# Moving SBUF buffers of a gated cross-attention and low-rank feed-forward kernel to other start addresses

## The chip, the cores and the metric

The kernel runs on the 8 cores of one Trainium2 chip, each core on its own 4 of the 32 batches, with no traffic between cores. The metric is the device time of the slowest core in microseconds (us). Times of one profiled execution are read from its trace.

## The reference

Per core `x` is 256 tokens (4 batches of 64) by 512 features, `ctx` is 4 by 64 by 128.

```
x = x + tanh(g_xattn) * xattn(layernorm(x), ctx)      # 64-channel attention, Wq Wk Wv Wskip
x = x + tanh(g_ffn)   * ffn(layernorm(x))
ffn(x):  scores = x @ Wr.T            # 64 experts, the best 16 get softmax gates G, the others 0
         h   = einsum('nd,krd->nkr', x, A)            # rank 16: 64 * 16 = 1024 hidden columns
         out = einsum('nkr,kdr->nd', h * G, B) * 2
```

## The kernel before

All instructions are written out by hand for each engine, with semaphores between the engines; each engine works its own list from top to bottom. The 256 tokens are two tiles of 128 (`t` = 0, 1).

The attention part comes first (some 21 us). Its matrices are plain float32, which TensorE takes in several passes per product (a `MATMUL` row of the trace is one pass). Short runs of matmuls on constant ones (`keep_busy`, L895) fill waits of TensorE.

The feed-forward part is what the change names. Its operands are split into a high and a low half of type float32r, which TensorE takes in one pass, and each product is the sum of three: high by high, low by high, high by low.
- `hidden` (L842 to L872) makes the 1024 hidden columns in 4 groups `g`. Weights (the operand that is loaded into the array) are 128-column blocks of `a_hi` or `a_lo`, the moving operand is 256 columns of `xft_hi` or `xft_lo`: 96 matmuls, on L856, L861 and L870.
- `score` (L818) makes the expert scores with weights `wr_hl`: 8 matmuls on L826. They are turned on L833, VectorE finds the gates (L587 to L614), and `turn_gates` (L836) transposes them on TensorE (L839), in the list behind the first third of group 2 of `hidden`.
- ScalarE copies the turned gates (`gates_t`, L427), VectorE multiplies each finished group by them (`multiply`, L620), ScalarE rounds the result to `hgt_hi` (L431), and VectorE forms the rest `hgt_lo` (`low_hg`, L626).
- `project_first` (L874) and `project_last` (L886) multiply by B, for tile 0 and tile 1, through `split_product` (L716 to L718). Weights are 128-column blocks of `hgt_hi` or `hgt_lo`, the moving operand is 512 columns (tile 0: 24 matmuls) or 256 columns (tile 1: 48 matmuls) of `b_hi` or `b_lo`. The block `j` of `project_first` waits for `hgt_lo` of group `j // 2` (L877) and for its `b_lo`, which VectorE (L636, L640) and GpSimd (L296) make.
- `finish` (L643) adds the residual on VectorE and SyncE stores the result.

SBUF buffers are laid one behind the other in the order of the calls of `sb` (L49), each on the next multiple of 32 bytes. The first, `qkc_sb`, starts at byte 16,512 of each partition, which is 129 times 128. From the sizes this gives the starts below, as the rest by 128; every block of weights or moving columns within these buffers begins at a multiple of 512 bytes from the start, so the rest is that of every block.

| buffers | role in TensorE | before | after |
|---|---|---|---|
| `a_hi`, `a_lo` | weights of `hidden` | 32 | 64 |
| `xft_hi`, `xft_lo` | moving operand of `hidden`, `score` | 0 | 0 |
| `wr_hl` | weights of `score` | 32 | 0 |
| `hgt_hi`, `hgt_lo` | weights of the projections | 0 | 64 |
| `b_hi`, `b_lo` | moving operand of the projections | 32 | 0 |
| `a_raw`, `b_raw`, `ident` | sources of the splits, identity | 32 | 0 |

Of the kernel before, what the change touches and what calls it, by code (L numbers as in the profile page):

```python
# [6 lines left out]
F32 = mybir.dt.float32  # L7
F32R = mybir.dt.float32r
# [5 lines left out]
P = 128  # L14
CORES = 8
EPS = 1e-5
REPLACED = -3.0e38
FFN_SCALING = 32.0 / 16
COLUMNS_COPIED = 13


def build_program(batches, C, N, M, K, RANK):

    TILES = batches * C // P
    CHUNKS = N // P
    HALVES = CHUNKS // 2
    KR = K * RANK
    KR_CHUNKS = KR // P
    GROUPS = KR_CHUNKS // 2
    TOK = TILES * P  # L30
    TOP = 8

    nc = bass.Bass("TRN2", target_bir_lowering=False)  # L33
# [12 lines left out]

    stack = ExitStack()

    def sb(name, shape, dt=F32):  # L49
        return stack.enter_context(nc.sbuf_tensor(name, shape, dt))  # L50

    def per_tile(name, shape, dt=F32):
        return [sb(f"{name}{t}", shape, dt) for t in range(TILES)]
# [6 lines left out]


    qkc = sb("qkc_sb", [P, 2 * C + M])
    wq, wk = (qkc[:, n * C:(n + 1) * C] for n in range(2))
    ctx_last = sb("ctx_sb", [P, M])
    ctx = [qkc[:, 2 * C:2 * C + M], ctx_last[:]]
    vs = sb("vs_sb", [P, 2 * P + 2])
# [2 lines left out]
    wr_raw = sb("wr_raw", [P, CHUNKS, K])  # L69
    wr_hl = sb("wr_hl", [P, CHUNKS, 2, K], F32R)  # L70
    a_raw = sb("a_raw", [P, GROUPS, CHUNKS, 2 * P])
    a_hi = sb("a_hi", [P, GROUPS, CHUNKS, 2 * P], F32R)
    a_lo = sb("a_lo", [P, GROUPS, CHUNKS, 2 * P], F32R)
    b_raw = sb("b_raw", [P, KR_CHUNKS, N])
    b_hi = sb("b_hi", [P, KR_CHUNKS, N], F32R)
    b_lo = sb("b_lo", [P, KR_CHUNKS, N], F32R)
    ident = sb("ident", [P, P])
    tanh_g = sb("tanh_g", [P, 2])
    table_warm = sb("table_warm", [P, 1])
    copied_zero = sb("copied_zero", [P, COLUMNS_COPIED])  # L80
    qk_product = sb("qk_product", [P, C])
# [26 lines left out]
    square_sum = per_tile("square_sum", [P, 1])  # L108
    variance = per_tile("variance", [P, 1])
    rstd_f = per_tile("rstd_f", [P, 1])  # L110
    xft_hi = sb("xft_hi", [P, CHUNKS, TOK], F32R)
    xft_lo = sb("xft_lo", [P, CHUNKS, TOK], F32R)
    score_t = sb("score_t", [P, TOK])
    scores_both = sb("scores", [P, TILES * K])
    scores = [scores_both[:, t * K:(t + 1) * K] for t in range(TILES)]
# [6 lines left out]
    gate_factor = per_tile("gate_factor", [P, 1])  # L122
    gates = per_tile("gates", [P, 2, K])
    gates_t = sb("gates_t", [P, TOK])
    hgt_hi = sb("hgt_hi", [P, KR_CHUNKS, TOK], F32R)
    hgt_lo = sb("hgt_lo", [P, KR_CHUNKS, TOK], F32R)
    result = per_tile("result", [P, N])

    bank = [stack.enter_context(nc.psum_tensor(f"bank{n}", [P, 512], F32)) for n in range(8)]
# [110 lines left out]
    with stack, nc.Block() as block:  # L240
# [249 lines left out]
        def _(dve):  # L490
            nc.vector.memset(g_bd[:], 0.0).then_inc(zeroed, 1)
            for n in range(COLUMNS_COPIED):
                nc.vector.tensor_copy(copied_zero[:, n:n + 1], nc.const_aps.tensor(0.0, (P, 1), F32))
# [72 lines left out]
            def scale_gates(t):  # L566
                if t == 0:
                    dve.wait_ge(tanh_made, 1)
                dve.wait_ge(ln2_step[t], 2)
                nc.vector.tensor_scalar(gate_factor[t][:], rstd_f[t][:], tanh_g[:, 1:2], FFN_SCALING, ALU.mult, ALU.mult).then_inc(ln2_step[t], 1)  # L570

# [445 lines left out]
```

## Time and profile before

| what | us |
|---|---|
| three runs | 50.78, 50.83, 49.57 |
| the profiled execution | 49.46 |
| its span on the slowest core | 47.9 |
| TensorE busy | 42.9 |
| VectorE, ScalarE, GpSimd busy | 29.1, 27.3, 19.3 |

The time of an execution holds some 1.6 us around the span from the first to the last instruction. A busy TensorE is one with a matmul under way; since matmuls overlap in the pipeline, the pace is read from the starts of successive rows, not from their durations.

### The profile page before, as it was taken

Reading aid. Unit: us, or ns where it says so; the run is one execution under the profiler, and the core shown is the slowest. Engines: PE = TensorE matmul, PEld = TensorE weight load, DVE = VectorE, ACT = ScalarE, POOL = GpSimd, SP = SyncE. Lnnn points to the kernel's source line nnn. Section 1 sums busy time; section 2 is a strip of 40 time slices with the busy share of each in tenths; the row PEclk is TensorE's granted clock in tenths of the full one; section 3 lists DMA queues with packets and bytes.
Section 4 is the critical chain, followed back from the end, with each engine's and each line's share of the span. In section 5 each row is a group of like instructions: output and inputs, shape, how many; then the busy total and the mean of one; then the engine's idle time right before and its main releaser. Section 6 shows DMA issues by size and latency. Waiting matters only on the chain.

```text
span 47.9 us, 1202 instructions; the slowest of 8 cores (46.8 to 47.9 us)
## 1 busy us (share of the span) xinstructions
PE 42.9 (90%) x335; PEld 37.1 (77%) x335; DVE 29.1 (61%) x105; ACT 27.3 (57%) x78; POOL 19.3 (40%) x30
## 2 busy tenths in 40 slices
PE   0999985999997999899999999999999999999700
PEld 1997765887864555679999999999888889999500
DVE  0803326999697693995879995999998206030110
ACT  0093260499999998589999999699941000000000
POOL 2300040031959487072589999204997000000000
PEclk9999999999999999999999999999999999999999
DMA  0289878999999999510000000000000000603002
GB/s 0 27 268 211 147 187 262 342 372 318 338 325 335 328 284 338 205 62 0 0 0 0 0 0 14 0 0 0 7 7 0 0 14 0 217 2 109 0 17 92
DMA packets 3031, 5.79 MB, mean 121 GB/s; under 512 B 336, under 2 KB 1872, under 8 KB 3024
## 3 DMA queue, kind: packets, MB, share of 16 engines
q1 hardware_dynamic: 2592, 5.31, 36.1%
q10 hardware_dynamic: 432, 0.39, 2.4%
q8 instruction: 3, 0.05, 0.4%
q14 instruction: 4, 0.03, 0.2%
HBM read 5.18 MB, written 0.52 MB: 119 GB/s over the span
## 4 chain that ended last, share of the span: by engine, by line
PE 71%; DMA 8%; DVE 8%; issue 4%; POOL 1%; ACTq 1%; DVEq 0%; POOLq 0%
DMA x_sb<-x 8%; PE bank L856 8%; PE bank L718 8%; PE bank L861 8%; PE bank L870 8%; PE bank L717 8%; PE bank L716 8%; PE bank L799 5%; PE bank L736 4%; PE bank L750 2%; PE bank L762 2%; PE bank L826 2%; PE bank L808 2%; DVE prob_t L532 2%; DVE minus_max L514 1%
## 5 line engine op out<-in xcount | busy, mean ns | idle before, releaser
L718 PE MATMUL bank<-b_hi,hgt_lo 128*128 128x256 f32 (+1 forms) x24 | 7.7, 320 | 0.0
L717 PE MATMUL bank<-b_lo,hgt_hi 128*128 128x256 f32 (+1 forms) x24 | 7.7, 319 | 0.0
L716 PE MATMUL bank<-b_hi,hgt_hi 128*128 128x256 f32 (+1 forms) x24 | 7.7, 319 | 0.0
L895 PE MATMUL bank<-const-bfloat16-1.0 128*128 128x128 bf16 x67 | 6.5, 265 | 1.1 <-PEq L33 1.1
L895 PEld LDWEIGHTS bank<-const-bfloat16-1.0 128*128 128x128 bf16 x67 | 5.7, 122 | 1.5 <-issue 1.2
L351 ACT ACTIVATE prob<-bank,minus_max 128x128 f32<-128x128 f32 x16 | 5.2, 402 | 2.2 <-DVE minus_max L514 2.2
L645 DVE TENSOR_TENSOR result<-bank,signed_x 128x256 f32<-128x256 f32 x4 | 1.6, 422 | 6.7 <-PE bank L718 6.7
L292 POOL TENSOR_TENSOR a_lo<-a_raw,a_hi 128x512 fp32r<-128x512 f32 x4 | 5.1, 1292 | 0.0
L296 POOL TENSOR_TENSOR b_lo<-b_raw,b_hi 128x512 fp32r<-128x512 f32 x3 | 3.8, 1298 | 2.7 <-ACT b_hi L345 2.7
L716 PEld LDWEIGHTS bank<-b_hi,hgt_hi 128*128 128x128 f32 x24 | 4.5, 189 | 0.4
L718 PEld LDWEIGHTS bank<-b_hi,hgt_lo 128*128 128x128 f32 x24 | 4.5, 188 | 0.4
L717 PEld LDWEIGHTS bank<-b_lo,hgt_hi 128*128 128x128 f32 x24 | 4.5, 188 | 0.4
L856 PE MATMUL bank<-xft_hi,a_hi 128*128 128x256 f32 x32 | 4.7, 283 | 0.0
L870 PE MATMUL bank<-xft_hi,a_lo 128*128 128x256 f32 x32 | 4.7, 283 | 0.0
L861 PE MATMUL bank<-xft_lo,a_hi 128*128 128x256 f32 x32 | 4.5, 283 | 0.0
L275 POOL TENSOR_TENSOR rstd<-mean_var,minus_half 128x1 f32<-128x1 f32 x2 | 1.1, 550 | 8.1 <-DVE mean_var L506 8.1
L856 PEld LDWEIGHTS bank<-xft_hi,a_hi 128*128 128x128 f32 x32 | 4.1, 188 | 0.2 <-issue 0.2
L285 POOL TENSOR_TENSOR prob_n<-prob,prob_rec 128x256 f32<-128x256 f32 x6 | 3.6, 612 | 1.6 <-DVE prob_rec L526 1.5
L345 ACT ACTIVATE b_hi<-b_raw 128x1024 fp32r<-128x1024 f32 x4 | 4.2, 1049 | 0.0
L870 PEld LDWEIGHTS bank<-xft_hi,a_lo 128*128 128x128 f32 x32 | 4.1, 188 | 0.0
L861 PEld LDWEIGHTS bank<-xft_lo,a_hi 128*128 128x128 f32 x32 | 4.1, 188 | 0.0
L301 POOL TENSOR_TENSOR a_lo<-a_raw,a_hi 128x512 fp32r<-128x512 f32 x2 | 2.6, 1286 | 2.5 <-DVE xf L557 1.7
(103 smaller groups left out, 85.0 us busy)
## 6 DMA issues: line engine op xcount, KB each, us to landing
b_raw<-b SPq DMA_DIRECT2D x4, 512.0 KB, 11.9
a_raw<-a SPq DMA_DIRECT2D x3, 512.0 KB, 9.3
a_raw<-a SPq DMA_DIRECT2D x2, 256.0 KB, 7.1
out<-result SPq DMA_DIRECT2D x4, 128.0 KB, 1.8
x_sb<-x ACTq DMA_DIRECT2D x3, 128.0 KB, 4.0
vs_sb<-vs SPq DMA_DIRECT2D x1, 129.0 KB, 5.7
qkc_sb<-qkc SPq DMA_DIRECT2D x1, 128.0 KB, 3.0
x_sb<-x SPq DMA_DIRECT2D x1, 128.0 KB, 5.6
```

The lines of the kernel that those rows point to most:

```text
L285: nc.gpsimd.tensor_tensor(unit(prob_n[t], t, u), unit(prob[t], t, u), unit(prob_rec[t], t, u).unsqueeze(2).to_broadcast([P, 2, M]), ALU.mu ...
L292: nc.gpsimd.tensor_tensor(a_lo[:, g, chunks], a_raw[:, g, chunks], a_hi[:, g, chunks].bitcast(F32), ALU.subtract).then_inc(a_lo_made, 1)
L296: nc.gpsimd.tensor_tensor(b_lo[:, j], b_raw[:, j], b_hi[:, j].bitcast(F32), ALU.subtract).then_inc(b_lo_made, 1)
L345: nc.scalar.activation(b_hi[:, own], b_raw[:, own], ACT.Copy).then_inc(b_hi_made, 1)
L351: w = nc.scalar.activation(unit(prob[t], t, u)[:, i], ps_e[t][u][:, i * M:(i + 1) * M], ACT.Exp, bias=unit(minus_max[t], t, u)[:, i:i + 1] ...
L716: nc.tensor.matmul(dst, hi_l, hi_r, start=start, stop=False)
L717: nc.tensor.matmul(dst, hi_l, lo_r, start=False, stop=False)
L718: return nc.tensor.matmul(dst, lo_l, hi_r, start=False, stop=stop)
L856: nc.tensor.matmul(dst, a_hi[:, g, c, own], xft_hi[:, c], start=n == 0 and c == 0, stop=False)
L861: nc.tensor.matmul(dst, a_hi[:, g, c, own], xft_lo[:, c], start=False, stop=False)
L870: w = nc.tensor.matmul(dst, a_lo[:, g, c, own], xft_hi[:, c], start=False, stop=n == 1 and c == CHUNKS - 1)
L895: nc.tensor.matmul(unused[:, 0:P], ones, ones, start=True, stop=True)
```

## The change

`sb` gets an offset. It keeps count of the bytes used, and ahead of a buffer it lays an unused buffer that fills up to the next multiple of 128 bytes, or to 64 bytes beyond one for `a_hi`, `a_lo`, `hgt_hi` and `hgt_lo`. No instruction is added, taken away, moved or given another shape.

```diff
+LINE = 128
+WEIGHT_OFFSET = 64
+MOVING_OFFSET = 0
-    def sb(name, shape, dt=F32):
+    used = 0
+
+    def sb(name, shape, dt=F32, offset=0):
+        nonlocal used
+        gap = (offset - used) % LINE
+        if gap:
+            stack.enter_context(nc.sbuf_tensor(f"gap_before_{name}", [P, gap // 4], F32))
+        size = 4 * int(np.prod(shape[1:]))
+        used += gap + -(-size // 32) * 32
         return stack.enter_context(nc.sbuf_tensor(name, shape, dt))
...
-    a_hi = sb("a_hi", [P, GROUPS, CHUNKS, 2 * P], F32R)
-    a_lo = sb("a_lo", [P, GROUPS, CHUNKS, 2 * P], F32R)
+    a_hi = sb("a_hi", [P, GROUPS, CHUNKS, 2 * P], F32R, WEIGHT_OFFSET)
+    a_lo = sb("a_lo", [P, GROUPS, CHUNKS, 2 * P], F32R, WEIGHT_OFFSET)
...
-    b_hi = sb("b_hi", [P, KR_CHUNKS, N], F32R)
-    b_lo = sb("b_lo", [P, KR_CHUNKS, N], F32R)
+    b_hi = sb("b_hi", [P, KR_CHUNKS, N], F32R, MOVING_OFFSET)
+    b_lo = sb("b_lo", [P, KR_CHUNKS, N], F32R, MOVING_OFFSET)
...
-    xft_hi = sb("xft_hi", [P, CHUNKS, TOK], F32R)
-    xft_lo = sb("xft_lo", [P, CHUNKS, TOK], F32R)
+    xft_hi = sb("xft_hi", [P, CHUNKS, TOK], F32R, MOVING_OFFSET)
+    xft_lo = sb("xft_lo", [P, CHUNKS, TOK], F32R, MOVING_OFFSET)
...
-    hgt_hi = sb("hgt_hi", [P, KR_CHUNKS, TOK], F32R)
-    hgt_lo = sb("hgt_lo", [P, KR_CHUNKS, TOK], F32R)
+    hgt_hi = sb("hgt_hi", [P, KR_CHUNKS, TOK], F32R, WEIGHT_OFFSET)
+    hgt_lo = sb("hgt_lo", [P, KR_CHUNKS, TOK], F32R, WEIGHT_OFFSET)
```

## Rows read from the trace of the kernel before

**Rows 1.** The page: span, busy time of the engines, chain that ended last by engine.

```profile
span 47.9 us, 1202 instructions; the slowest of 8 cores (46.8 to 47.9 us)
...
PE 42.9 (90%) x335; PEld 37.1 (77%) x335; DVE 29.1 (61%) x105; ACT 27.3 (57%) x78; POOL 19.3 (40%) x30
...
PE 71%; DMA 8%; DVE 8%; issue 4%; POOL 1%; ACTq 1%; DVEq 0%; POOLq 0%
```

**Rows 2.** Busy time by stretch, core 1: clock, DMA share and GB/s last.

```profile
22.00:24.00 2.00, 2.00 (x20) 2.00 (x19) 1.28 (x3) 1.91 (x6) 0.67 (x2) 1.00 0.00 0
30.00:32.00 2.00, 2.00 (x20) 2.00 (x19) 2.00 (x4) 1.59 (x4) 0.25 (x1) 1.00 0.00 0
36.00:38.00 2.00, 2.00 (x11) 1.58 (x10) 1.29 (x2) 0.08 (x1) 0.79 (x1) 1.00 0.00 0
42.00:44.00 2.00, 2.00 (x20) 2.00 (x18) 0.42 (x1) 0.00 (x0) 0.00 (x0) 1.00 0.08 29
```

**Rows 3.** Chain that ended last, in order: start us, us, what.

```profile
11.59 0.23 PE bank L895 x4
...
28.96 0.22 PE bank L839 x2
...
30.13 0.95 PE bank L870 x8
...
33.91 0.23 PE bank L716
...
39.53 0.12 PE bank L716
...
45.11 0.13 PE bank L718
```

**Rows 4.** TensorE's timeline, core 1, two neighbouring float32 groups: start, us.

```profile
8.22 1.46 PE L736 MATMUL bank<-g_bd,xn 128*128 128x256 f32 x6
9.52 0.27 PE L723 MATMUL bank<-vs_sb,qkc_sb 128*128 128x128 f32 x1
```

**Rows 5.** TensorE's timeline, core 5: first and last of `project_last` (48).

```profile
38.82 0.28 PE L716 MATMUL bank<-b_hi,hgt_hi 128*128 128x256 f32 x1
...
44.34 0.28 PE L718 MATMUL bank<-b_hi,hgt_lo 128*128 128x256 f32 x1
```

**Rows 6.** Weight loads by line and shape: busy us, mean ns of one.

```profile
L716 PEld LDWEIGHTS bank<-b_hi,hgt_hi 128*128 128x128 f32 x24 | 4.5, 189 | 0.4
...
L856 PEld LDWEIGHTS bank<-xft_hi,a_hi 128*128 128x128 f32 x32 | 4.1, 188 | 0.2 <-issue 0.2
```

**Rows 7.** VectorE's timeline, core 1: scores, gates, the multiply and split chain.

```profile
23.41 0.42 DVE L574 COPY score_t<-bank 128x256 f32<-128x256 f32 x1 [0.20 <-PE bank L826]
...
27.98 0.73 DVE L614 TENSOR_SCALAR gates<-bank,gate_rec,gate_factor 128x128 f32<-128x128 f32 x2
...
29.90 1.30 DVE L620 TENSOR_TENSOR bank<-bank,gates_t 128x512 f32<-128x512 f32 x2 [0.59 <-ACT gates_t L427]
...
35.30 0.68 DVE L626 TENSOR_TENSOR hgt_lo<-bank,hgt_hi 128x512 fp32r<-128x512 f32 x1
36.18 0.69 DVE L626 TENSOR_TENSOR hgt_lo<-bank,hgt_hi 128x512 fp32r<-128x512 f32 x1 [0.21 <-ACT hgt_hi L431]
36.79 0.68 DVE L640 TENSOR_TENSOR b_lo<-b_raw,b_hi 128x512 fp32r<-128x512 f32 x1
```

**Rows 8.** ScalarE's timeline, core 1: last split of A, gates.

```profile
23.74 1.99 ACT L334 ACTIVATE a_hi<-a_raw 128x1024 fp32r<-128x1024 f32 x2
25.82 0.73 ACT L423 ACTIVATE bank<-scores,minus_top,rstd_f 128x64 f32<-128x64 f32 x2
...
29.44 0.36 ACT L427 ACTIVATE gates_t<-bank 128x256 f32<-128x256 f32 x1
```

**Rows 9.** TensorE's timeline, core 1: the turned gates, block `j` = 4 of `project_first`.

```profile
28.80 0.38 PE L839 MATMUL bank<-ident,gates 128*128 128x128 f32 x2
...
36.56 0.40 PE L716 MATMUL bank<-b_hi,hgt_hi 128*128 128x512 f32 x1
```

**Rows 10.** GpSimd's timeline, core 1: its three blocks of `b_lo`.

```profile
32.98 3.81 POOL L296 TENSOR_TENSOR b_lo<-b_raw,b_hi 128x512 fp32r<-128x512 f32 x3 [2.73 <-ACT b_hi L345]
```

## The prediction

> **What bounds the kernel now.** I read the page first: the chain that ended last lies on TensorE for 71% of the span, and TensorE has a matmul under way for 42.9 of 47.9 us [rows 1]. Then the stretches: from 22 us on TensorE is busy in every microsecond, at a granted clock of 1.00, which is 2.4 GHz, whether three other engines work beside it (22 to 24 us) or none (42 to 44 us, where VectorE has 0.42 us of work and the DMA share is 0.08) [rows 2]. So the feed-forward part is TensorE's own pace, and anything that changes the pace changes the end.
>
> That pace is read from starts in the chain. From 30.13 to 33.91 us stand four groups of 8 matmuls of `hidden`: 3.78 / 32 = 0.1181 us for 256 columns. From 33.91 to 39.53 stand 24 of 512 columns: 0.2342 us each. From 39.53 to the start of the last, at 45.11, are 47 steps of 256 columns: 0.1187 us [rows 3]. One column a cycle at 2.4 GHz would be 0.1067 and 0.2133 us. The float32 passes of the attention part show what little comes on top: six passes of 256 columns take 9.52 - 8.22 = 1.30 us, 0.2167 us each [rows 4], and a pass of 128 columns, on L839, takes 0.11 us [rows 3]; twice the columns, twice the time, so such a pass spends two cycles (0.833 ns) on a column and 3 ns besides. With the same 3 ns the one-pass matmuls should take 0.1093 and 0.2165 us. They take 0.0088 to 0.0094 and 0.0177 more: some 8%, in float32r alone, which asks for a column every cycle. The ones matmuls, of two bytes a column, take 0.23 / 4 = 0.0575 us for 128 columns [rows 3], 0.001 over their floor by this view.
>
> **The change part by part.** No instruction changes, so the only cost or gain is what the new addresses do to memory accesses. The four operands are all that differ at full rate: the weights of `hidden` go from 32 bytes beyond their moving operand's residue to 64, those of the projections from 32 short of it to 64 beyond, those of `score` from 32 to 0.
>
> The excess is the term in question. `hidden` and `score`: 104 x 0.0088 = 0.92 us. `project_first`: 24 x 0.0177 = 0.42. `project_last`: 48 x 0.0094 = 0.45. Together 1.79 us, 3.6% of the profiled 49.46 us. No row shows these matmuls at another distance, so what the move does to the excess is bounded from both sides: it goes wholly (-1.79) or doubles (+1.79). I take that it goes, on three readings. It is absent where TensorE needs a column only every second cycle, so the cause is a supply that falls short at full rate, not the clock. It is there with all other engines and the DMA idle, so the partner is TensorE's own second read, the weight load: one is under way all the time in `hidden` and 79% of the time in `project_first` [rows 2], 188 ns each [rows 6]. And on core 5 the same 48 matmuls of `project_last` take 5.52 / 47 = 0.1174 us a step against 0.1187 on core 1 [rows 3, 5], at the same addresses: how the two streams meet in time matters, which is what addresses can change. Against it: a load is as long in both stages, yet the excess for 512 columns is twice that for 256, and swapping which operand sits at 32 and which at 0 leaves it at 0.1181 and 0.1187. That keeps my chance for it low.
>
> If the excess goes, not all of 1.79 us reaches the end, because other engines then are late. I follow TensorE through. By `turn_gates` it would be 60 matmuls ahead, 0.53 us (the first four wait for their chunks anyway), so at 28.27 instead of 28.80 us [rows 9]. But the second gates are made at 27.98 + 0.73 = 28.71 [rows 7], only 0.12 us ahead of the second transpose of the kernel before (28.80 + 0.11). VectorE's chain ahead of it moves up by no more than the 0.20 us that its copy of the scores waited for TensorE [rows 7]; the scores come some 14 x 0.0088 = 0.12 us earlier. I take 0.12 plus half of the 0.12 us in hand: 0.18 us is kept there, 0.35 lost to a new wait on L839. Behind it 40 matmuls of `hidden` give 0.35 us: `project_first` starts 0.53 us earlier. Its first 12 matmuls give 0.21, so block `j` = 4 is reached 0.74 us earlier, at 35.82. It needs `hgt_lo` of group 2, ready at 35.30 + 0.68 = 35.98 [rows 7]; that chain starts from `gates_t` on ScalarE at 29.44, whose work has run without a gap since the split of A ended at 25.73 [rows 8], so it moves by 0.05 us at most. TensorE waits till about 36.05: of the lead 36.56 - 36.05 = 0.5 is left. The last `hgt_lo` (36.87) and the last `b_lo` (37.47) are ready before blocks 6 and 7 come, at 37.35 and 38.0; GpSimd's blocks end at 36.79 [rows 10], and block 6, which needs the last of them, is later too. The second half of `project_first` gives 0.21 and `project_last` 0.45. Sum: 0.50 + 0.21 + 0.45 = 1.16 us, and 49.46 - 1.16 = 48.3 us.
>
> The other buffers go to multiples of 128 too. VectorE, ScalarE and GpSimd then read and write from other residues. I cost that at nothing, between a gain of 0.2 us (the copy's wait) and a loss of 0.3: VectorE's row of work between 29.90 and 37.47 is what would carry it, and it lies within 0.6 us of TensorE's need only at block 4 (36.56 - 35.98) [rows 7, 9]. Cover gone, each 0.1 us of it is 0.1 us at the end.
>
> **The rivals.** First, placement is not the cause: the excess belongs to the full-rate stream itself, and the time stays at 49.46. For it stand the proportion to columns and the indifference to swapped residues. The three runs alone spread from 49.57 to 50.83, and the profiled execution lies at their low end. The Trainium skill speaks for this one: "SBUF — State Buffer", section "Who interferes with whom", gives TensorE two read ports, one for the moving operand and one for the weight load, and lets it wait for nobody. By it no address would help, and the time would be 49.5 us. No row here shows the ports; the rows show a stream 8% short of its pace, for which that rule alone has no reason.
>
> Second, part of it goes. The distance of 32 may be half a conflict and 64 a smaller one: half the excess is 0.9 us, of which 0.3 is lost at the gates: 48.8 us.
>
> Third, it gets worse. Blocks that start on the same kind of line meet at every step where a distance of 32 met at some; then each 256 columns lose more than now. All 200 units of 256 columns (104 + 24 x 2 + 48) lie on the path, so 5 ns a unit is 1.0 us, and from there on the kernel is slower by 2%. A half more excess gives 50.4 us, twice the excess 51.3.
>
> Fourth, the gaps miss: the count of bytes would have to differ from where buffers really lie. It starts from a multiple of 128 and rounds to 32 as the buffers do, so I leave this 2%, with 49.46 us.
>
> **How the numbers follow.** The excess goes nearly whole: 0.40, at 48.3 us (47.6, if TensorE waits for nobody, to 48.6). Placement is no cause: 0.33, the gaps miss: 0.02, both 49.46. Part of it goes: 0.15, at 48.8. Worse: 0.10. About 2% is what a measurement of this kernel tells from no change, so the line is 48.47 below and 50.45 above. Of the first case 0.28 lies under the line and 0.12 above it, of the partial one 0.02 under: faster 0.30. Of the worse case 0.06 lies beyond 50.45: slower 0.06. The rest, 0.64, is within 2%. Both signs do not share the weight evenly: the range 47.6 to 49.9 takes in the first four cases and leaves out the worse one and the tails.
>
> **What would show it.** In the changed kernel's chain: steps of 0.109 us in `hidden` and `project_last` and 0.216 in `project_first` if the excess goes; 0.118, 0.234 and 0.119 if placement is no cause; more if it is worse. New waits of TensorE on VectorE's gates at L839 (0.3 us) and ahead of block 4 (0.2 us). The float32 passes of the attention part keep 0.217 and 0.109. The prediction is wrong if the steps stay, if they shrink and the time does not follow, or if VectorE's and GpSimd's rows grow by over 5% from their new addresses.

## The result and the profile after

The changed kernel takes 49.3 us (median of 22 runs, 48.88 to 50.74) where the kernel before takes 50.69 (22 runs, 49.31 to 52.71). In more than half the runs of before, and in fewer of the changed kernel, the time is some 1.5 us longer (in the changed kernel's such runs one or two cores are that much longer, at a granted clock of 1.00), so the medians lie further apart than the kernels do, and only the other runs are compared. They give a ratio of 0.9939, interval 0.9917 to 0.9961. That is a gain of 0.30 us, between 0.19 and 0.41. Forecast were 48.3 us, a gain of 1.16 from 49.46.

The profiled execution after took 49.66 us. Its slowest core, 5, got its input 0.5 us later than core 1 (its first product starts at 8.35 instead of 7.85), so core 1 is read here, as before. The page of the changed kernel: span, busy time, chain by engine; its numbers hardly differ from [rows 1].

```profile
span 48.1 us, 1202 instructions; the slowest of 8 cores (46.8 to 48.1 us)
...
PE 43.2 (90%) x335; PEld 37.1 (77%) x335; DVE 29.1 (61%) x105; ACT 27.3 (57%) x78; POOL 19.2 (40%) x30
...
PE 70%; DMA 10%; DVE 8%; issue 4%; POOL 1%; ACTq 1%; DVEq 0%; POOLq 0%
```

The chain of the changed kernel, core 1, answers to [rows 3]: start, us, what. All lines are 11 further down: L850 is the turned gates, L867, L872, L881 are `hidden`, L727 to L729 the projections.

```profile
29.05 0.22 PE bank L850 x2
...
30.21 0.94 PE bank L881 x8
31.16 0.94 PE bank L867 x8
...
33.99 0.23 PE bank L727
34.22 0.24 PE bank L728
...
39.59 0.12 PE bank L727
...
44.92 0.13 PE bank L729
```

The paces are worked out as they were before. `hidden`: (33.99 - 30.21) / 32 = 0.118 us. `project_first`: (39.59 - 33.99) / 24 = 0.2333. `project_last`: (44.92 - 39.59) / 47 = 0.1134, against 0.1187. Only the last has visibly moved. The pair of turned gates on L850 takes 0.22 us, as on L839: no new wait.

The same view of core 3, the end of `project_first` and of `project_last`, shows that not even that is the same on every core:

```profile
38.91 0.23 PE bank L729
...
44.68 0.13 PE bank L729
```

From 38.91 + 0.23 = 39.14 to 44.68 are 47 steps of 0.1179 us: another rhythm, at the same addresses. The float32 passes stay where they were [rows 4]. TensorE's timeline, core 1:

```profile
7.85 1.97 PE L747 MATMUL bank<-g_bd,xn 128*128 128x256 f32 x8 [0.83 <-DVE xn L521]
9.65 0.38 PE L734 MATMUL bank<-vs_sb,qkc_sb 128*128 128x128 f32 x2
```

(9.65 - 7.85) / 8 = 0.225 us with the step into the group; the steps inside are 0.2158.

Paces below are means of successive starts, in ns for one matmul, taken over every matmul of a stage and leaving out the steps into it. "Distance" is the start of the weights less the start of the moving operand, by 256 bytes (why by 256 is what the bench of distances by 256, below, answers).

| stage | distance before, after | pace before | pace after | saved, us |
|---|---|---|---|---|
| `hidden`, 96 x 256 columns | 32, 192 | 118.1 to 118.5 | 117.4 to 117.8 (core 3: 115.9) | 0.04 to 0.09 |
| `project_first`, 24 x 512 | 96, 64 | 234.1 | 233.4 | 0.02 |
| `project_last`, 48 x 256 | 96, 64 | 118.7 (cores 5, 6: 117.4) | 113.45 (core 3: 117.8) | 0.25 |

The sum is 0.31 to 0.36 us where `project_last` went from 118.7 to 113.45; on cores 3, 5 and 6 the steps shrank by 0.25 to 0.3 us. Both lie inside the measured 0.19 to 0.41.

### The profile page after: what moved, and what is told of

Same layout as the page of the kernel before. It is cut to its first block, busy times and chain, and to the rows that moved or that the text cites. A ratio compares the mean times of both kernels' runs of the same rounds, so it can differ in the third digit from the quotient of the medians.

```text
span 48.1 us, 1202 instructions; the slowest of 8 cores (46.8 to 48.1 us)
## 1 busy us (share of the span) xinstructions
PE 43.2 (90%) x335; PEld 37.1 (77%) x335; DVE 29.1 (61%) x105; ACT 27.3 (57%) x78; POOL 19.2 (40%) x30
## 4 chain that ended last, share of the span: by engine, by line
PE 70%; DMA 10%; DVE 8%; issue 4%; POOL 1%; ACTq 1%; DVEq 0%; POOLq 0%
DMA x_sb<-x 10%; PE bank L867 8%; PE bank L872 8%; PE bank L881 8%; PE bank L727 8%; PE bank L729 8%; PE bank L728 8%; PE bank L810 5%; PE bank L747 4%; PE bank L761 2%; PE bank L773 2%; PE bank L837 2%; PE bank L819 2%; DVE prob_t L543 2%; DVE minus_max L525 1%
## 5 line engine op out<-in xcount | busy, mean ns | idle before, releaser
L727 PE MATMUL bank<-b_hi,hgt_hi 128*128 128x256 f32 (+1 forms) x24 | 7.6, 316 | 0.0
L729 PE MATMUL bank<-b_hi,hgt_lo 128*128 128x256 f32 (+1 forms) x24 | 7.6, 316 | 0.0
L303 POOL TENSOR_TENSOR a_lo<-a_raw,a_hi 128x512 fp32r<-128x512 f32 x4 | 5.1, 1301 | 0.0
L727 PEld LDWEIGHTS bank<-b_hi,hgt_hi 128*128 128x128 f32 x24 | 4.5, 188 | 0.4
L729 PEld LDWEIGHTS bank<-b_hi,hgt_lo 128*128 128x128 f32 x24 | 4.5, 188 | 0.4
L881 PE MATMUL bank<-xft_hi,a_lo 128*128 128x256 f32 x32 | 4.7, 282 | 0.0
L867 PE MATMUL bank<-xft_hi,a_hi 128*128 128x256 f32 x32 | 4.6, 281 | 0.0
L872 PE MATMUL bank<-xft_lo,a_hi 128*128 128x256 f32 x32 | 4.5, 282 | 0.0
L867 PEld LDWEIGHTS bank<-xft_hi,a_hi 128*128 128x128 f32 x32 | 4.1, 188 | 0.2 <-issue 0.2
L881 PEld LDWEIGHTS bank<-xft_hi,a_lo 128*128 128x128 f32 x32 | 4.1, 188 | 0.0
L872 PEld LDWEIGHTS bank<-xft_lo,a_hi 128*128 128x128 f32 x32 | 4.0, 188 | 0.0
L510 DVE BATCH_NORM_STATS2 stats<-x_sb 128x6 f32<-128x256 f32 x4 | 1.6, 420 | 3.6 <-DMA x_sb<-x 3.6
```

The lines of the kernel that those rows point to most:

```text
L303: nc.gpsimd.tensor_tensor(a_lo[:, g, chunks], a_raw[:, g, chunks], a_hi[:, g, chunks].bitcast(F32), ALU.subtract).then_inc(a_lo_made, 1)
L727: nc.tensor.matmul(dst, hi_l, hi_r, start=start, stop=False)
L729: return nc.tensor.matmul(dst, lo_l, hi_r, start=False, stop=stop)
L867: nc.tensor.matmul(dst, a_hi[:, g, c, own], xft_hi[:, c], start=n == 0 and c == 0, stop=False)
L872: nc.tensor.matmul(dst, a_hi[:, g, c, own], xft_lo[:, c], start=False, stop=False)
L881: w = nc.tensor.matmul(dst, a_lo[:, g, c, own], xft_hi[:, c], start=False, stop=n == 1 and c == CHUNKS - 1)
```

## The experiments

The theory on record said that the excess over the float32 floor is a meeting of the moving stream with the weight load, and goes with the right distance. Its rivals were that the stream itself is slow, and that other buffers' moves carry the gain. "Bench" kernels run the kernel before and then, behind its last projection, runs of matmuls of one kind on its own buffers; their total time means nothing, and only the steps inside a run are read.

**Distances by 128, on a bench** (`map_residues`). 20 runs of 24 matmuls of 256 columns and 4 runs of 12 of 512, each with its own pair of starts:

```diff
+            for i in range(24):
+                nc.tensor.matmul(bank[3][0:128, 0:256], flat(a_hi)[:, i % 31 * 128 + 16:i % 31 * 128 + 144], flat(b_hi)[:, i % 15 * 256 + 24:i % 15 * 256 + 280], start=True, stop=True)
...
```

> The kernel before with 24 blocks of extra float32r matmuls behind its last one: weights cut from a_hi, moving columns from b_hi, at chosen rests by 128 bytes; 24 matmuls of 256 columns a block (20 blocks), 12 of 512 (4 blocks). The added products are thrown away. Distance theory (the excess is set by the weights' rest less the moving operand's): blocks of the same distance have the same pace whatever the single rests are, 118 ns at distance 32, about 113 at 64 and another value at 0. Own-rest theory (the excess is set by where the moving operand alone starts): the pace follows the moving operand's rest and not the weights'. Chance theory (the pace is one of several locked rhythms that a stage falls into by its timing): paces differ as much between cores at one pair of rests as between pairs of rests. With 512 columns all three expect 2 to 4 ns less spread per matmul than twice that of 256.

TensorE's timeline, core 0, three of the runs with the moving operand at rest 0 (start, us, matmuls) and weights at 48, 64 and 80:

```profile
53.77 3.00 PE L982 MATMUL bank<-b_hi,a_hi 128*128 128x256 f32 x24
56.61 2.88 PE L984 MATMUL bank<-b_hi,a_hi 128*128 128x256 f32 x24
59.34 2.96 PE L986 MATMUL bank<-b_hi,a_hi 128*128 128x256 f32 x24
```

The second run takes 59.34 - 56.61 = 2.73 us, 0.1138 us a step, the first 2.84, 0.1183. With weights at 0, 16, 32, ... 112: 120.0, 120.0, 120.1, 118.2, 113.3, 116.65, 116.9, 119.9 ns by the means; the cores agree within 0.1, save core 2 in the first two runs (119.4 and 118.3). So distance alone, with nothing else going on, moves the pace by 7 ns: that placement is no cause is refuted. But the least is 113.3, not 109.3, and 512 columns take 226.7 to 233.3, never 216.5. And runs whose distance agrees by 128 don't agree in pace (32 by 128 gave 120.1 with the moving operand at 0 and 118.2 with it at 32), so something was still missorted.

**Shorter loads, and zeros** (`map_loads`). The same bench with weight blocks of 128, 64 or 32 columns, and with all operands zero.

> The kernel before with extra blocks behind its last matmul, products thrown away: moving 256, 512 and 128 columns of b_hi at rest 0 by weights of 128, 64 and 32 columns of a_hi at rest 32, three of them at rest 64 too, and three blocks in which both operands are zeros. Theory that the weight load is the partner: fewer weight columns make a shorter load and less excess, at 256 columns from 9 ns (128 columns) to about 5 (64) and 2 (32), and zeros change nothing. Rival that the full-rate stream is short of its pace by itself: 118 ns at 256 and 234 at 512 columns, whatever the weight columns. Rival that the array's power holds the pace: zeros give 109 and 216 ns.

At one pair of starts 256 moving columns take 120.1 ns with 128 weight columns, 116.7 with 64 and 117.1 with 32: a shorter load helps. 512 columns take 233.3, 231.1, 233.3: it hardly helps there. 128 columns take 111.7, 60.0 and 60.0: with 128 weight columns the load is the longer of the two. Zeros give 118.2, 113.3 and 233.2, the same as data at those starts, so what the operands hold makes no difference.

**All weights at 0** (`weights_at_0`). The changed kernel with one number undone:

```diff
-WEIGHT_OFFSET = 64
+WEIGHT_OFFSET = 0
```

> The changed kernel with the feed-forward weights at multiples of 128 bytes too, so every buffer at rest 0. Distance theory: hidden and both projections share a distance of 0 and so differ from the changed kernel (117.4, 233.4, 113.4 ns) all three, the time by 0.2 us or more either way. If only the moving operand's rest of 0 counts, the paces and the time are those of the changed kernel, ratio to the kernel before 0.994.

Measured: 49.42, 49.48, 50.71 and 50.87 us, against a median of 49.55 for the kernel before (49.20 to 51.18); too few runs for an interval. The chain, core 1:

```profile
30.20 0.96 PE bank L881 x8
31.16 0.96 PE bank L867 x8
32.12 0.96 PE bank L872 x8
```

Eight matmuls of `hidden` take 0.96 us, 119.7 ns each by the means, 0.15 us more over the 96 than before; `project_last` takes 119.8 and `project_first`, the other way, 227.9 ns. Aligning everything is no gain; 256 and 512 columns want different distances.

**The projections alone** (`projections_alone`). `a_hi`, `a_lo` and `wr_hl` back at rest 32 by 128.

```diff
-    a_hi = sb("a_hi", [P, GROUPS, CHUNKS, 2 * P], F32R, WEIGHT_OFFSET)
+    a_hi = sb("a_hi", [P, GROUPS, CHUNKS, 2 * P], F32R, 32)
...
```

> The changed kernel with a_hi, a_lo and wr_hl back at rest 32, as in the kernel before; everything else as changed. Hidden should go back to 118.3 ns, the projections keep 233.4 and 113.4 ns. If the gain is the projections', some 0.25 us of the 0.3 us stay: ratio 0.995. If it lies elsewhere (other engines' buffers, starts), the ratio comes out at 1.000.

Ratio 0.9995 (0.9966 to 1.0024). `project_last` had its 113.4 ns on six cores (117.8 on cores 3 and 4), but `hidden`, meant to be as before, was slower, 119.9 ns: its distance had come to be 160 instead of 32. The run separates nothing, but with the bench it gave the next theory: the period is 256 bytes.

**Distances by 256, on a bench** (`map_distance_256`). All eight distances twice, the second time in another order and with a matmul of another width ahead of each run; 512 columns once; some again with both starts moved by 128.

> The kernel before with extra blocks behind its last matmul, their products thrown away: weights from a_hi, moving columns from b_hi at a multiple of 256 bytes, and the weights 0, 32, 64, 96, 128, 160, 192 and 224 bytes beyond one. 24 matmuls of 256 columns a block, twice over: once in that order and once in another order with one matmul of another width ahead of each block; then 12 of 512 columns for each; then some blocks again with the moving columns 128 bytes further. Theory (the distance of the two operands by 256 bytes sets the pace, and at some distances two rhythms are possible): the same distance gives the same pace in every pass (0: 120, 32: 118.2, 96: 118.6, 160: 120, 224: 116.9 ns), save for 64 and 192, which come out at 113.3 or 117.7, whichever the step ahead of them leads into; 512 columns 227 at 0 and 228.9 to 234 elsewhere. Rival (the distance by 128 bytes is all): 128 as 0, 160 as 32, 192 as 64, 224 as 96. Rival (the order of the blocks decides): the second pass differs from the first at most distances.

TensorE's timeline, core 0: 256 columns at distances 0, 32, 64, 96, then 512 columns at 0, 32, 64:

```profile
44.50 3.04 PE L976 MATMUL bank<-b_hi,a_hi 128*128 128x256 f32 x24
47.38 3.00 PE L978 MATMUL bank<-b_hi,a_hi 128*128 128x256 f32 x24
50.22 2.90 PE L980 MATMUL bank<-b_hi,a_hi 128*128 128x256 f32 x24
52.96 3.04 PE L982 MATMUL bank<-b_hi,a_hi 128*128 128x256 f32 x24
...
90.74 2.90 PE L1016 MATMUL bank<-b_hi,a_hi 128*128 128x512 f32 x12
93.47 2.95 PE L1018 MATMUL bank<-b_hi,a_hi 128*128 128x512 f32 x12
96.27 2.96 PE L1020 MATMUL bank<-b_hi,a_hi 128*128 128x512 f32 x12
```

2.88, 2.84 and 2.74 us for 24 matmuls of 256 columns; 2.73 and 2.80 for 12 of 512. The means of core 0:

| distance | 0 | 32 | 64 | 96 | 128 | 160 | 192 | 224 |
|---|---|---|---|---|---|---|---|---|
| 256 columns | 120.0 | 118.3 | 113.5 | 120.0 | 118.4 | 119.8 | 117.8 | 117.8 |
| again, other order | 119.3 | 118.5 | 114.2 | 117.4 | 118.7 | 119.5 | 117.8 | 116.7 |
| 512 columns | 226.7 | 233.4 | 233.7 | 234.3 | 231.7 | 233.3 | 228.9 | 233.1 |

With both starts moved by 128, 256 columns take 119.9 at 0, 117.7 and 117.9 at 192, and at 64 once 117.8 and once 114.0; 512 columns take 227.1, 233.3 and 230.0 at 0, 64, 192. So the distance by 256 sorts the paces, and the operands' own rests don't; at 64 there are two values (in the first pass core 2 had 117.8 too), which a later experiment takes up. Distance 96, the projections' before, gave two values here too, 120.0 and 117.4; the cores of before had two, 118.7 and 117.4 [rows 3, 5]. At 224 the passes differ as well. Nor is the period 512: at 64, moving both starts changed the distance itself by 256, and 512 columns took 233.3 where they had taken 233.7. So a distance allows one, two or three paces, and the order of the runs has a part in which of them comes.

**Everything by 256** (`line_256`).

```diff
-LINE = 128
+LINE = 256
```

Now `hidden` is at 64 as well, instead of 192.

> The changed kernel with multiples of 256 bytes in place of 128, so that the weights lie 64 bytes beyond the moving operand by 256 in hidden as in the projections (as changed, hidden is at 192). Theory of distance by 256: projections unchanged (233.4 and 113.4 ns); hidden at 113.4 if it finds the quick rhythm (0.4 us less: ratio 0.986) or 117.7 as before (ratio 0.994). Theory of distance by 128: nothing changes, ratio 0.994.

Ratio 0.9939 (0.9894 to 0.9985): no more than the change itself. The chain, core 3:

```profile
28.44 0.36 PE bank L850 x2
28.80 0.92 PE bank L872 x8
29.72 0.91 PE bank L881 x8
...
33.34 0.23 PE bank L727
```

Eight matmuls of `hidden` take 0.91 us, 114 to 116 ns by the means of the cores; `project_last` kept 113.6 ns on six of them and had 117.8 on cores 2 and 6. But the turned gates now take 0.36 us instead of 0.22. That is the wait that had been forecast for the change: TensorE reaches them early and VectorE is still at them. In the means, 0.11 us of it is new, out of some 60 x 4 ns = 0.24 us won ahead of it.

**Each tile at its own distance** (`split_tiles`). As above, and the two tiles of `hgt` get a gap between them, so that `project_first` is at 0 (best for 512 columns) and `project_last` at 64.

```diff
-    hgt_hi = sb("hgt_hi", [P, KR_CHUNKS, TOK], F32R, WEIGHT_OFFSET)
+    hgt_hi = sb("hgt_hi", [P, KR_CHUNKS, TOK + 64], F32R, 0)
...
+    def last(ap, j):
+        return ap[:, j, P + 16:2 * P + 16]
```

> The same with hgt_hi and hgt_lo laid out so that tile 0's blocks start at a distance of 0 from b (by 256) and tile 1's at 64, by a gap between the halves: the best distance that the maps show for 512 columns and for 256. project_first should go from 233.4 to about 227.5 ns (24 matmuls, 0.14 us less), project_last stay at 113.4; ratio some 0.003 below that of the run with multiples of 256. If the pace goes by the weights' own place, project_first stays at 233.

Ratio 0.9924 (0.9863 to 0.9985). `project_first` fell to 227.7 to 231.3 ns, but `project_last`, still at distance 64, ran at 117.8 on all cores instead of 113.4: what was won ahead of it was lost in it (47 x 4.3 ns = 0.2 us). That suggests that the quick rhythm depends on how the stage is entered; a bench below tests it.

**Gaps alone, and each half of the change alone** (`gaps_alone`, `projections_at_64`, `hidden_at_192`). Multiples of 256 with chosen distances: those of before, then with the projections' new one alone, then with the new one of `hidden` alone.

```diff
+LINE = 256
...
+    a_hi = sb("a_hi", [P, GROUPS, CHUNKS, 2 * P], F32R, 32)
...
+    hgt_hi = sb("hgt_hi", [P, KR_CHUNKS, TOK], F32R, 96)
```

(32, 96 in the first; 32, 64 in the second; 192, 96 in the third; `wr_hl` at 32, 32, 128.)

> The changed kernel with multiples of 256 bytes and the feed-forward operands put back to the distances of the kernel before (weights less moving operand by 256: hidden and score 32, projections 96). All other buffers move as far as in the change. Theory (distance alone): the paces of the kernel before come back, 118.3, 234.1 and 118.7 ns, ratio 1.000 within 0.002. Rival (part of the gain is the other buffers', read and written by VectorE, ScalarE, GpSimd and the DMAs): ratio 0.997 or less with those paces.

> The same, with the projections at 64 as in the change, hidden and score kept at 32 as before. Paces 118.3, 233.4 and 113.4 ns (117.8 on a core that misses the quick rhythm). The steps sum to 24 x 0.7 + 47 x 5.2 = 0.26 us less: ratio 0.995. The rival of the other buffers: the ratio of gaps_alone less 0.005.

> The same, with hidden at 192 as in the change and the projections kept at 96 as before (score at 128). Paces 117.5, 234.1 and 118.7 ns; the steps sum to 96 x 0.8 = 0.08 us less: ratio 0.998.

| kernel | ratio | interval | `hidden` | `project_first` | `project_last` |
|---|---|---|---|---|---|
| gaps alone | 1.0028 | 0.9984 to 1.0073 | 118.4 | 234.1 | 118.65 (two cores 117.4) |
| projections at 64 | 0.9970 | 0.9936 to 1.0004 | 118.2 | 233.2 | 113.5 |
| `hidden` at 192 | 1.0023 | 0.9989 to 1.0057 | 117.4 to 117.8 (one core 115.9) | 234.3 | 117.4 (one core 118.7) |

The chain of the second, core 1, first and last step of each projection:

```profile
33.67 0.23 PE bank L727
...
39.27 0.12 PE bank L727
...
44.60 0.13 PE bank L729
```

(44.60 - 39.27) / 47 = 0.1134. The paces follow the distances: with the old ones at new places every pace is an old one, so the move of the other buffers brings no gain in them. Only `project_last` at 96 changes without a change of its distance: 117.4 instead of 118.7 ns, on two cores of the first kernel and seven of the third, the two paces that the cores of before had. None of the three times can be told from the kernel before by its interval; it is the paces that say where the gain is, and the kernel with the projections alone has the large term. All three ratios came out 0.002 to 0.004 above what was expected of them, the third beyond its interval. They share their runs of before, so that may be chance, but a cost of the gaps themselves of 0.1 to 0.2 us is not excluded.

**What leads in, and two-byte operands** (`map_rhythm_bf16`). On a bench, 8 matmuls of 512 columns at one distance, none to two matmuls on ones, then 16 of 256 columns at distance 64 or 192; behind them the same widths on bfloat16 copies of real values, at four distances.

> The kernel before with extra blocks behind its last matmul, products thrown away. First 18 pairs: 8 matmuls of 512 columns at distance 0, 192 or 64, then none, one or two ones matmuls, then 16 of 256 columns at distance 64 or 192. If the rhythm is set by the step that leads in, the same distance gives 113.3 ns behind some leads and 117.8 behind others, alike on all cores; if by chance, cores differ. Then bfloat16 operands of real values, 256, 512 and 128 columns at distances of 0, 64, 128 and 192. If float32r's excess is the bytes asked for (4 a column), bfloat16 (2 a column) shows next to none: 109, 216 and 56 ns at every distance. If it is the rate of columns, bfloat16 shows the same: 113 to 120 and 227 to 234 ns.

TensorE's timeline, core 0. First 256 columns at distance 64 that follow 512 columns at 0, then 256 columns at 64 that follow 512 columns at 192 (the row behind each is where they end); then bfloat16:

```profile
47.07 2.05 PE L983 MATMUL bank<-b_hi,a_hi 128*128 128x256 f32 x16
48.96 2.00 PE L985 MATMUL bank<-b_hi,a_hi 128*128 128x512 f32 x8
...
69.93 1.98 PE L1011 MATMUL bank<-b_hi,a_hi 128*128 128x256 f32 x16
71.75 2.00 PE L1013 MATMUL bank<-b_hi,a_hi 128*128 128x512 f32 x8
...
113.77 1.92 PE L1066 MATMUL bank<-mb,wb 128*128 128x256 bf16 x16
115.52 1.91 PE L1068 MATMUL bank<-mb,wb 128*128 128x256 bf16 x16
...
122.92 2.32 PE L1076 MATMUL bank<-mb,wb 128*128 128x512 bf16 x10
125.08 2.32 PE L1078 MATMUL bank<-mb,wb 128*128 128x512 bf16 x10
```

The same 16 matmuls at the same distance take 1.89 us in the first case and 1.82 in the second, 117.8 and 113.3 ns by the means, and so on all eight cores. At distance 192 the same two values come: behind a lead at 192 it is 117.8 on all cores, with two matmuls on ones between them 113.3 on all. So there are two rhythms, and the step that leads in chooses, though not always alike: behind a lead at 0 and two matmuls on ones, five cores ran 192 at 113.3 and three at 117.8, and so it was with 64 behind a lead at 192 and two matmuls on ones. Core 3 of the changed kernel and all cores of the split tiles had shown the slower one. In bfloat16 there is one value at all four distances: (115.52 - 113.77) / 16 = 0.1094 us, (125.08 - 122.92) / 10 = 0.216, and 55.9 ns for 128 columns. That is the floor which the prediction had drawn from float32's passes, 0.1093 and 0.2165.

**The best of all** (`best_layout`), beside the changed kernel again on the same chip (`as_changed`, no edit). Multiples of 256, `hidden` and `score` at 64, tile 0 of `hgt` at 192 and tile 1 at 64, so that the lead-in is the quick one:

```diff
+LINE = 256
...
+    hgt_hi = sb("hgt_hi", [P, KR_CHUNKS, TOK + 64], F32R, 192)
...
+    def last(ap, j):
+        return ap[:, j, P + 32:2 * P + 32]
```

> The changed kernel laid out by the maps: multiples of 256 bytes; a_hi, a_lo and wr_hl 64 beyond (hidden and score at distance 64); hgt with a gap between the halves of the tokens, tile 0's blocks at distance 192 from b and tile 1's at 64, as 512 columns at 192 led into 113.3 ns for 256 columns at 64 on every core. Paces expected: hidden 114 to 116 ns with a wait of some 0.1 us at the turned gates, project_first 228.8 (as changed 233.4), project_last 113.4 ns. Against the change as it is, 24 x 4.6 = 0.11 us less in project_first and 0.1 to 0.15 less ahead of it: ratio to the kernel before 0.988 to 0.990. If the rhythms fall otherwise in the kernel than in the map, project_last shows 117.8 and the ratio is 0.993.

> The changed kernel as it is, beside the layout by the maps on the same chip: ratio to the kernel before 0.994, paces 117.4 to 117.8, 233.4 and 113.4 ns.

Ratios to the kernel before: 0.9911 (0.9874 to 0.9948) and 0.9921 (0.9884 to 0.9958). The two can't be told apart. The chain of the best layout, core 1:

```profile
28.21 0.35 PE bank L856 x2
...
31.31 0.91 PE bank L878 x8
32.22 0.91 PE bank L887 x8
33.13 0.23 PE bank L733
...
38.64 0.12 PE bank L733
...
43.97 0.13 PE bank L735
```

`hidden` at 0.91 us for eight, `project_first` at (38.64 - 33.13) / 24 = 0.2296, `project_last` at (43.97 - 38.64) / 47 = 0.1134: all three are quicker than before on this core. But on six cores the gates are waited for (0.35 instead of 0.22 us), three cores of eight fall into the slower rhythm in `project_last`, and two need some 250 ns in `project_first`, in a stretch of lower granted clock. Busy time by stretch (granted clock third from the end), core 5 of these two, then core 1:

```profile
34.00:37.00 3.00, 3.00 (x14) 2.47 (x13) 2.79 (x5) 1.00 (x2) 2.40 (x2) 0.81 0.02 5
34.00:37.00 3.00, 3.00 (x15) 2.38 (x14) 2.67 (x5) 0.80 (x2) 2.22 (x2) 1.00 0.01 3
```

On core 5 the granted clock was 1.00 from 30 to 33 us, with TensorE busy throughout, and 0.81 from 34 to 37 us; 24 matmuls at 250 instead of 229.5 ns are 0.5 us. A mean clock of 0.979 to 0.986 on some cores came in five of the six runs of this layout, in one of six of the changed kernel beside it and in none of the changed kernel's first 22. So on cores 4 and 5 the clock took back more than the layout had won there; what brought it down is not shown.

**Short loads at four distances** (`map_short_loads`). Weights of 32 and 64 columns at 0, 64, 128, 192.

> The kernel before with extra blocks behind its last matmul, products thrown away: weights of 32 and of 64 columns, moving 256, 512 and 128 columns, at distances of 0, 64, 128 and 192. Theory that the distance works through the weight load and the rest of the excess is the stream's own: with 32 columns the paces hardly depend on the distance (within 1 ns at 256 columns) and still lie at 116 to 118, 229 to 234 and 60 ns. Theory that all of the excess is the load's: with 32 columns they fall near 110, 217 and 57 ns at some distance.

TensorE's timeline, core 0, 32 columns at 0 and 64 with 256 moving columns, then the first two with 512:

```profile
46.36 2.44 PE L976 MATMUL bank<-b_hi,a_hi 128*32 128x256 f32 x20
48.63 2.43 PE L978 MATMUL bank<-b_hi,a_hi 128*32 128x256 f32 x20
50.90 2.43 PE L980 MATMUL bank<-b_hi,a_hi 128*32 128x256 f32 x20
...
55.43 2.47 PE L984 MATMUL bank<-b_hi,a_hi 128*32 128x512 f32 x10
57.74 2.48 PE L986 MATMUL bank<-b_hi,a_hi 128*32 128x512 f32 x10
60.06 2.47 PE L988 MATMUL bank<-b_hi,a_hi 128*32 128x512 f32 x10
```

2.27 us for 20 both times: with 32 columns 113.4 ns at all four distances, where 128 weight columns gave 113.5 to 120.0; with 64 columns 113.3, save 116.7 at distance 128. (At distance 160 the earlier bench had 117.1 with 32 columns, so the dependence shrinks with the load and is not gone everywhere.) 512 columns take 229.6 to 232.1 with 32 weight columns and 227.9 to 231.6 with 64: at distance 0 that is more than the 226.7 with 128, so there a shorter load doesn't help. 128 columns take 60.0. No load tried, and no distance, brought float32r to bfloat16's pace.

## Why the prediction was wrong

**TensorE's pace bounds the end: right.** Chain and busy time hardly changed, and the 0.25 to 0.36 us by which the steps shrank is the measured gain within its interval.

**The excess is real and float32r's alone: right.** Bfloat16 at the same widths lies on the floor that the prediction had drawn (109.2 and 215.9 ns against 109.3 and 216.5).

**"I take that it goes": the step that failed.** The term was -1.79 us; it measured about -0.35. Two things were taken together in it. One part of the excess went with nothing that was tried: in float32r the best of any distance, rhythm or load is 113.3 ns for 256 columns, 226.7 for 512 and 60.0 for 128, some 4, 11 and 4 ns above bfloat16. Over the 152 matmuls of 256 columns and 24 of 512 that is 152 x 4.0 + 24 x 10.2 ns = 0.85 us of the 1.79. The first rival, that the excess belongs to the stream itself, had this half right. The other part, 0 to 7 ns a matmul, does come of the two operands' addresses, so the mechanism was right in kind; but it isn't a matter of one good distance. `hidden` came to 192 by 256 and kept all but 0.5 to 0.9 ns on seven cores. `project_first` kept all but 0.7, since at 512 columns distance 64 is no better than 96. Only `project_last` lost its part, 5.2 ns a step on five cores and 4.0 on two. That it came to 64 by 256 and `hidden` to 192 was luck, as the change counts by 128. The second rival, that part goes, came nearest: it put the part at half, and a fifth went.

**The three readings behind that step.** That two-cycle passes lack the excess speaks for a supply that falls short at four bytes a column, and bfloat16 at two bytes, with no excess, fits it; it did not show that the partner was wholly the load. That the load is the partner holds for the part that moves at 256 columns, where shorter loads make it smaller; at 512 columns they didn't. Core 5's other pace at the same addresses was well read as a matter of how the streams meet, but it is a second rhythm, and having two of them is what a placement alone can't settle. The counter-evidence that the prediction named deserved more weight: of the excess that doubled with the columns at an equal load, 4 ns at 256 and 10 at 512 stayed at every placement. Its other half misled: by 256 bytes the "swapped" residues are two distances, 32 and 96, whose paces happen to lie close.

**Port rule.** At equal instructions and with all other engines idle, the distance between the two operands alone moved 256 columns of float32r from 113.3 to 120.0 ns. The Trainium skill, "SBUF — State Buffer", section "Who interferes with whom", lets the two reads of TensorE go on independently and TensorE wait for nobody; the measurement decides against that for float32r with loads of 128 columns, while in bfloat16 none of four distances made a difference, as the rule has it. The Trainium skill, "TensorE: Matmul & The Clock Gate", section "Wait — 56ns, not 53.3ns?", puts one matmul at its columns over 2.4 GHz and some 2.5 ns: bfloat16 agrees (55.9, 109.2, 215.9), float32r does not in any run here (60.0, 113.3, 226.7 at best).

**New waits, 0.35 us at the gates and 0.2 ahead of block 4: not reached.** `hidden` gave 0.04 to 0.09 us instead of 0.92 on seven cores, less than the 0.12 us in hand. (That figure is mis-summed: 28.91 - 28.71 is 0.20; the forecast doesn't hang on it, as block 4 came out as the later bound.) In the kernels where `hidden` did speed up, the first of these waits came, at its place: 0.11 us of some 0.24. Ahead of block 4 nothing beyond 0.02 us came (a step of 251 instead of 227 ns on one core of the split tiles).

**Other buffers at nothing: right** within its interval (gaps alone 1.0028, 0.9984 to 1.0073), and the busy times of VectorE, ScalarE and GpSimd, 29.1, 27.3 and 19.2 us, did not grow.

**Open.** Why the stream's own part is 4 ns at 128 and at 256 columns but 11 at 512, why the period is 256 bytes, and what picks a rhythm besides the step that leads in, which didn't decide it on every core, is not settled. Nor is a gain of the best layout over the change, or what lowered its clock.

## What to carry to other kernels

In float32r at full rate, the distance by 256 bytes between weight block and moving block is worth up to 7 ns per 128x128 by 256 matmul, so measure all eight distances in runs on a bench, for each moving width, before choosing offsets; aligning both was among the worst for 256 columns and the best for 512. Before costing an excess as removable, run the same instruction at every distance and with a shorter load: what stays at all of them is not the edit's to win. And put one stage's gain against the next wait, since here the first 0.1 us of a quicker `hidden` was already all the slack that VectorE's gates left.

## What the runs showed of the hardware that had not been expected

- Two fixed rhythms for one stream of float32r matmuls at the same addresses: 113.3 or 117.8 ns for 256 columns at distances 64 and 192, on one core kept over all 47 steps of a stage (113.4 on core 1, 117.9 on core 3 of the changed kernel). At 96 there were 117.4, 118.7 and 120.0.
- The paces depend on the distance by 256 bytes, not by 128 (512 columns take 226.7 ns at distance 0 and 231.7 at 128), and not on where either operand lies by itself (with both starts moved by 128, distance 0 still took 227.1).
- Float32r in one pass stayed above bfloat16 in every run here: 60.0, 113.3, 226.7 ns at best for 128, 256, 512 columns, against 55.9, 109.2, 215.9.
- A load of 128 float32r columns beside 128 moving columns is the bound: 111.7 ns, against 60.0 with 64 or 32 weight columns.
